# Router rows transposed by DMA instead of TensorE in a graph-attention and mixture-of-experts kernel

### What is the reference?

```python
def gnn(f, adj):                         # f = layernorm(x)
    output, q, k = f @ weight, f @ wq, f @ wk
    alpha = relu(q @ k.T) * (adj != 0)
    return softmax(alpha, axis=1) @ output
def ffn(x2):                             # x2 = layernorm(x), 8192 rows
    top, idx = top_k(x2 @ Wg, 2)         # 8 experts
    p = softmax(top)
    return sum(p[c] * (relu(x2 @ W1[idx[c]]) @ W2[idx[c]]) for c in (0, 1))
x = x + gnn(layernorm(x), adj)
x = x + ffn(layernorm(x))
```

### Which lines change?

Batches 0 to 14: ScalarE writes the high half of x2 in float16 (`x2_high`) from the rows in X, and VectorE the low half (`x2_low`) from X2S, both in row order into X2R, which is the memory of XN seen as float16. SyncE then transposes the eight tiles of 128 x 512 by DMA into X2T, which has grown from two tiles to four. `xn_tiles` of the next batch waits until all eight have landed, since it writes the same memory. The four `logits` stand behind the last V product. The load of x for the next batch is issued after the first two DMA transposes. GpSimd scatters tiles 0 and 1 of a batch where it scattered all four, and tiles 2 and 3 behind the rows of the following batch. Batch 15 is transposed on TensorE as before (`x2_t_last`, `x2_low_last`). The diff, without the semaphore's declaration and the calls for batch 15:

```diff
@@ -146,7 +146,7 @@
         RL = sb("RL", [P, 2, N], F32)
         EX = sb("EX", [P, 2, N], F32)
         X2S = sb("X2S", [P, 2, JT, WIDE], F32)
-        X2T = sb("X2T", [P, 2, 2 * KT, P], F16)
+        X2T = sb("X2T", [P, JT, 2, KT, P], F16)
         LG = sb("LG", [P, JT, E], F32)
         top = sb("top", [P, JT, E], F32)
...
@@ -338,6 +339,7 @@
         XFT = XN[:, :, :].rearrange("p j d -> p (j d)").bitcast(F16).rearrange(
             "p (b a k n) -> p b a k n", b=2, a=2, k=KT)
         HH = RL[:, :, :].rearrange("p a n -> p (a n)").bitcast(F16).rearrange("p (b a n) -> p b a n", b=2, a=2)
+        X2R = XN[:, :, :].rearrange("p j d -> p (j d)").bitcast(F16).rearrange("p (a j d) -> p a j d", a=2, j=JT)
         YF = [t[:, a, :, :].rearrange("p j n -> p (j n)").bitcast(F32).rearrange("p (s d) -> p s d", s=SUB)
               for t in (XTH, XTL) for a in range(2)]
         HB = [ACC[0], ACC[1]]
@@ -391,9 +393,19 @@
                     sp.dma_start_transpose(MKT[:, :, j * P:(j + 1) * P],
                                            MK[:, j * N:(j + 1) * N]).then_inc(maskt_loaded, 16)
+            def x2_t(r, a, tiles=range(JT)):
+                for j in tiles:
+                    sp.wait_ge((x2t_high, x2t_low)[a], 4 * r + j + 1)
+                    if a == 0 and j == 0 and not (isinstance(r, int) and r == 0):
+                        sp.wait_ge(logits_psum, 4 * r)
+                    settle(sp)
+                    sp.dma_start_transpose(X2T[:, j, a], X2R[:, a, j]).then_inc(x2t_loaded, 16)
+
             def load_x(b, par, first=False):
                 if not first:
                     sp.wait_ge(x2_ready, 4 * (b - 1))
+                    settle(sp)
+                    sp.wait_ge(x2t_high, 4 * (b - 1))
                     settle(sp)
                     sp.wait_ge(x1_stored, 16 * (b - 1))
                     settle(sp)
@@ -450,11 +462,16 @@
                 if not last:
                     load_adj(b + 2)
                 if not (last and par == 1):
+                    load_weights(i + par, 1 - par, b + 1)
                     if not (isinstance(b, int) and b == 0):
+                        x2_t(b - 1, 0, (0, 1))
                         load_x(b + 1, 1 - par)
-                    load_weights(i + par, 1 - par, b + 1)
+                        x2_t(b - 1, 0, (2, 3))
+                        x2_t(b - 1, 1)
                     mask_t(b + 1)
                 if last and par == 1:
+                    x2_t(b - 1, 0)
+                    x2_t(b - 1, 1)
                     sp.wait_ge(x2_ready, 4 * (B - 1))
                     sp.wait_ge(x1_stored, 16 * (B - 1))
@@ -555,19 +572,19 @@
                 pool.wait_ge(ln2_scale, 2 * (r + 1))
                 if not isinstance(r, int) or r >= 2:
                     pool.wait_ge(rows_scattered[par], 2 * JT * 16 * turn)
-                    pool.wait_ge(x2t_psum, 4 * (r - 1))
+                    pool.wait_ge(x2t_low, 4 * (r - 1))
                 settle(pool)
                 for j in range(JT):
                     pool.tensor_scalar(X2S[:, par, j, 0:D], Xt(par, j), rr[:, 1, j:j + 1], nb[:, 1, j:j + 1],
                                        ALU.mult, ALU.add).then_inc(x2_ready, 1)
-            def scatter(r, par):
+            def scatter(r, par, tiles=range(JT)):
                 pool.wait_ge(slot_ready, 2 * (r + 1))
                 settle(pool)
                 pool.wait_ge(gate_steps, 6 * (r + 1))
                 settle(pool)
-                for j in range(JT):
+                for j in tiles:
                     for c in range(2):
                         pool.indirect_dma_start(
                             out=sorted_x[c], out_offset=bass.IndirectOffsetOnAxis(ap=slot[:, par, j, c:c + 1], axis=0),
@@ -580,10 +597,14 @@
                 if not static or b > 0:
                     layernorm_scale(r, 1)
                     rows(r, 1 - par, i - 1 + par)
+                if not static or b > 1:
+                    scatter(r - 1, par, (2, 3))
                 if not (last and par == 1):
                     layernorm_scale(b + 1, 0)
                 if not static or b > 0:
-                    scatter(r, 1 - par)
+                    scatter(r, 1 - par, (0, 1))
+                if last and par == 1:
+                    scatter(r, 1 - par, (2, 3))
             graph(0, 0)
             graph(0, 1)
@@ -652,10 +673,10 @@
                 act.wait_ge(ln1_scale, 2 * (b + 1))
                 for j in tiles:
-                    if j == 0 and not isinstance(b, int):
+                    if j == 0 and (not isinstance(b, int) or b > 0):
                         act.wait_ge(xnt_psum, 4 * b)
-                    elif j == 0 and b > 0:
-                        act.wait_ge(xnt_psum, 4 * b)
+                        if not isinstance(b, int) or b > 1:
+                            act.wait_ge(x2t_loaded, 2 * JT * 16 * (b - 1))
                     act.activation(XN[:, j, :], Xt(par, j), ACT.Identity, scale=rr[:, 0, j:j + 1],
                                    bias=nb[:, 0, j:j + 1]).then_inc(xn_ready, 1)
 
@@ -665,11 +686,18 @@
                     act.activation(XTH[:, par, :, j * P:(j + 1) * P],
                                    TX[j % 2][:, :].rearrange("p (k n) -> p k n", k=KT), ACT.Copy).then_inc(xnt_high, 1)
-            def x2_t(r, j):
-                act.wait_ge(x2t_psum, 4 * r + j + 1)
-                if not isinstance(r, int) or r > 0 or j >= 2:
-                    act.wait_ge(logits_psum, 4 * r + j - 1)
-                act.activation(X2T[:, j % 2, 0:KT, :], TX[j % 2][:, :].rearrange("p (k n) -> p k n", k=KT),
+            def x2_high(r, par):
+
+                act.wait_ge(ln2_scale, 2 * (r + 1))
+                for j in range(JT):
+                    act.activation(X2R[:, 0, j, :], Xt(par, j), ACT.Identity, scale=rr[:, 1, j:j + 1],
+                                   bias=nb[:, 1, j:j + 1]).then_inc(x2t_high, 1)
+
+            def x2_t_last(j):
+                act.wait_ge(x2t_psum, j + 1)
+                if j == 0:
+                    act.wait_ge(logits_psum, 4 * (B - 1))
+                act.activation(X2T[:, j, 0], TX[j % 2][:, :].rearrange("p (k n) -> p k n", k=KT),
                                ACT.Copy).then_inc(x2t_high, 1)
             def gate(r):
@@ -724,19 +752,15 @@
                     act.activation(PR[:, 0, j, :], EX[:, j % 2, :], ACT.Copy, scale=srs[:, j:j + 1]).then_inc(prob_high, 1)
                 routed = not isinstance(b, int) or b > 0
+                if routed:
+                    x2_high(b - 1, 1 - par)
                 relu(0)
                 relu(1)
                 for j in range(JT):
-                    if j == JT - 1 and routed:
-                        x2_t(b - 1, 0)
-                        x2_t(b - 1, 1)
                     exp_and_high(j)
                     if j + 2 < JT:
                         relu(j + 2)
                 for j in range(JT):
-                    if j == 2 and routed:
-                        x2_t(b - 1, 2)
-                        x2_t(b - 1, 3)
                     if j == 3 and front:
                         xn_tiles(b + 1, 1 - par)
                     act.wait_ge(v_psum, 4 * b + j + 1)
...
@@ -894,10 +918,17 @@
                                       TX[j % 2][:, :].rearrange("p (k n) -> p k n", k=KT),
                                       XTH[:, par, :, j * P:(j + 1) * P], ALU.subtract).then_inc(xnt_low, 1)
-            def x2_low(r, j):
+            def x2_low(r, par, j):
                 dve.wait_ge(x2t_high, 4 * r + j + 1)
-                dve.tensor_tensor(X2T[:, j % 2, KT:2 * KT, :], TX[j % 2][:, :].rearrange("p (k n) -> p k n", k=KT),
-                                  X2T[:, j % 2, 0:KT, :], ALU.subtract).then_inc(x2t_low, 1)
+                dve.wait_ge(x2_ready, 4 * r + j + 1)
+                settle(dve)
+                dve.tensor_tensor(X2R[:, 1, j, :], X2S[:, par, j, 0:D], X2R[:, 0, j, :],
+                                  ALU.subtract).then_inc(x2t_low, 1)
+
+            def x2_low_last(j):
+                dve.wait_ge(x2t_high, 4 * (B - 1) + j + 1)
+                dve.tensor_tensor(X2T[:, j, 1], TX[j % 2][:, :].rearrange("p (k n) -> p k n", k=KT),
+                                  X2T[:, j, 0], ALU.subtract).then_inc(x2t_low, 1)
             for t in range(1, 8, 2):
                 dve.wait_ge(wt_transposed, t + 1)
@@ -1193,23 +1224,23 @@
                     dve.scalar_tensor_tensor(out=PR[:, 1, j, :], in0=EX[:, j % 2, :], scalar=srs[:, j:j + 1],
                                              in1=PR[:, 0, j, :], op0=ALU.mult, op1=ALU.subtract).then_inc(prob_low_ready, 1)
+                if routed:
+                    x2_low(b - 1, 1 - par, 0)
                 masked_max(0)
                 masked_max(1)
-                for j in range(JT):
-                    if j == JT - 1 and routed:
-                        x2_low(b - 1, 0)
-                        x2_low(b - 1, 1)
+                if routed:
+                    x2_low(b - 1, 1 - par, 1)
```

(69 more changed lines are left out.)

### What did one profiled run look like?

The page is one execution under the profiler, slowest core; times in us unless marked ns, Lnnn a source line. Parts: engine busy times, 40 slices in busy tenths (PEclk is TensorE's granted clock), DMA queues, the critical chain, the costliest instruction groups (busy, mean ns, idle before and its releaser), DMA issues. The chain is left out here.

```text
span 1305.3 us, 24120 instructions
## 1 busy us (share of the span) xinstructions
PE 1215.6 (93%) x7816; PEld 707.5 (54%) x7816; DVE 799.1 (61%) x2238; ACT 510.3 (39%) x902; POOL 502.0 (38%) x536
## 2 busy tenths in 40 slices
PE   7879999999999999999999997895999999699995
PEld 4334445445445445445444544563777777477773
DVE  4646677677677678667767766675444444244442
ACT  3425345335435434534533532332333333233331
POOL 1001423432441441442342243572455446454454
PEclk9989999999999999999999999997999999799998
DMA  7113434533532532533443223595888879688886
GB/s 258 54 37 105 159 101 131 183 108 102 191 117 82 195 131 78 181 143 107 140 179 106 74 99 132 183 198 132 164 169 177 174 164 205 137 179 173 171 165 81
DMA packets 119795, 184.91 MB, mean 142 GB/s; under 512 B 42400, under 2 KB 46496, under 8 KB 119712
## 3 DMA queue, kind: packets, MB, share of 16 engines
q1 hardware_dynamic: 88032, 108.14, 27.0%
q0 software_dynamic: 31680, 75.65, 26.1%
HBM read 82.95 MB, written 92.41 MB: 134 GB/s over the span
## 5 line engine op out<-in xcount | busy, mean ns | idle before, releaser
L572 POOL DMA_INDIRECT sorted_x<-X2S,slot x128 | 124.9, 976 | 256.3 <-DVE X2S L881 207.0
L1352 PE MATMUL ACC<-XN,W1H 128*128 128x256 f16 (+1 forms) x1440 | 195.1, 253 | 2.8 <-DVE XN L958 2.8
L1352 PE MATMUL ACC<-VV,PR 128*128 128x512 f16 x768 | 176.6, 381 | 0.4
L1352 PE MATMUL ACC<-XN,W1L 128*128 128x256 f16 (+1 forms) x720 | 166.3, 252 | 0.0
L1352 PE MATMUL ACC<-XTH,WM 128*128 128x512 f16 x512 | 156.2, 382 | 3.9 <-DVE WM L952 3.9
L614 POOL DMA_INDIRECT out_dram<-XTH,token x72 | 112.2, 1559 | 121.4 <-DVE XTH L1285 108.3
L1352 PE MATMUL ACC<-WV,XTH 128*128 128x512 f16 x512 | 152.3, 379 | 0.0
L1352 PE MATMUL ACC<-TT,XTH 128*128 128x512 f16 x512 | 152.3, 379 | 0.0
L614 POOL DMA_INDIRECT out_dram<-XTL,token x68 | 105.8, 1556 | 99.0 <-DVE XTL L1285 76.7
L1352 PEld LDWEIGHTS ACC<-XN,W1H 128*128 x1440 | 129.9, 99 | 14.1 <-issue 3.2
L705 ACT ACTIVATE TT<-ACC 128x512 f16<-128x512 f32 x64 | 38.2, 597 | 227.9 <-PE ACC L1352 227.9
(11 more groups left out here) (231 smaller groups left out, 2129.3 us busy)
## 6 DMA issues: line engine op xcount, KB each, us to landing
XBUF<-sorted_x SPq DMA_DIRECT2D x50, 528.0 KB, 4.3
XBUF<-in_x_dram SPq DMA_DIRECT2D x16, 1024.0 KB, 5.5
ADJ<-in_adj_dram SPq DMA_DIRECT2D x16, 1024.0 KB, 5.3
out_dram<-XBUF SPq DMA_DIRECT2D x16, 1024.0 KB, 5.0
XBUF<-sorted_x SPq DMA_DIRECT2D x40, 264.0 KB, 4.0
wraw<-in_L_ffn_W_dram SPq DMA_DIRECT2D x16, 512.0 KB, 6.3
sorted_x<-X2S,slot POOLq DMA_INDIRECT x128, 3.6
out_dram<-XTH,token POOLq DMA_INDIRECT x72, 5.9
```

Source lines behind the costliest of these rows:

```text
L572: pool.indirect_dma_start(out=sorted_x[c], out_offset=bass.IndirectOffsetOnAxis(ap=slot[:, par, j, c:c + 1], axis=0), in_=X2S[:, par, j, : ...
L1352: last = pe.matmul(bank, left(a, k), right(c, k), start=(k == 0 and n == 0), stop=(k == whole - 1 and n == 2))
```

### How long did it take before?

| | |
|---|---|
| time, median of 3 (lowest to highest) | 1306.35 us (1306.08 to 1308.22) |
| the profiled execution: its time, its span | 1307.38 us, 1305.3 us |
| TensorE matmuls busy, share of the span | 1215.6 us, 93% |
| VectorE | 799.1 us, 61% |
| ScalarE | 510.3 us, 39% |
| GpSimd | 502.0 us, 38% |
| DMA transposes of the mask (MKT from MK) | 64, median 2.5 us from issue to landing |

### Did it help?

The kernel now needs 2.1% more time.

The changed kernel takes 1334.53 us (median of 4, 1332.57 to 1335.57) against 1306.74 us for the kernel before (median of 4): 1.0209 times as long, interval 1.0192 to 1.0227, or 27.8 us more. TensorE in it waits longer for XN in each of 14 batches, and behind each of these waits it works for some microseconds at half its clock.

A forecast was written before the change was run, and what follows sets the result against it. Each attention batch was taken to be as long as the chain from first scores to XN: 0.8 us more over 14 batches, 11 us, less 1.5 us in batch 15, about 10 us more. Forecast 1317 us, range 1302 to 1334.

The forecast's parts named there:

- TensorE can't use the 2.0 us that it is spared: Attention batches: transposes of XN reached about 2.0 us sooner, but the saving becomes waiting, about 3.4 us a batch.
- The chain from the first scores through the softmax and the statistics to XN sets the length of a batch, and gets 0.8 us longer: Attention batches: three low halves add 1.8 us to the chain, two removed before its last link save 1.0 us.
- about 10 us more: Whole kernel: 0.8 us a batch over 14 batches, 11 us, less some 1.5 us in batch 15.
- Three low halves at 0.6 us each have no room on VectorE: VectorE's softmax, behind the second to fourth masked maximum: no idle time, so three times 0.6 us is charged.
- Batch 15, which waits for no next XN, gets some 1.5 us shorter: Last attention batch: no next XN to wait for, so some 1.5 us comes off the added time.
- The DMA transposes land before they matter: End of each attention batch: the eight DMA transposes should land some us before XN needs its buffer.
- The clock falls in TensorE's longer wait: TensorE's wait for XN: a clock fall in every batch would cost some 2 us each, the range's upper side.
- The other side: added halves in gaps, 1291 us: VectorE's softmax: halves fall into gaps, chain 1.0 us shorter in 14 batches, about 1291 us; faster was given 0.16.

### Why was the prediction wrong?

The kernel took 1334.53 us where 1317 us was forecast. The main cause of the measured 27.8 us: in 14 batches TensorE waits 3.0 us for the normalised rows XN of the next batch in place of 0.6 us, and its granted clock falls to 0.50 in that wait and stays low for some 3 to 5 us after it. With 20 transposes of a constant put into the wait, the clock stayed at 1.00 and the kernel took 1316.25 us: 18.3 us are the clock, 9.4 us what is left, the longer chain to XN, in which VectorE now makes three low halves of x2 (0.69 us each) ahead of the reciprocals of the softmax. With these taken out of the chain as well, it took 1288.94 us.

- **TensorE can't use the 2.0 us that it is spared.** Right. It is spared two groups of eight transposes a batch, and the wait for XN takes them up: 0.56 us became 3.00 us, where 3.4 us was forecast. The 2.0 us were a little too much: they added the durations of the two groups, 1.04 and 1.07 us, but from the start of each to the start of what followed it took 0.87 and 0.91 us (493.08 to 493.95, 499.54 to 500.45).
- **The chain from the first scores through the softmax and the statistics to XN sets the length of a batch, and gets 0.8 us longer.** Right. The statistics begin 13.53 us after the first relu, where it was 12.89 us: 0.64 us. By the periods at full clock it is 0.8 us a batch (48.1 against 47.3 us). At full clock the whole change costs 9.4 us, and "about 10 us more" was the sum.
- **Three low halves at 0.6 us each have no room on VectorE.** Right. Each stood 0.61 us ahead of a reciprocal for which ScalarE was waiting. With all four ahead of the first masked maximum the kernel took 1306.54 us, 28.0 us less than with three of them in the chain; and three other operations of 0.69 us in the same place made the kernel before 26.7 us slower, with no DMA transposes.
- **Batch 15, which waits for no next XN, gets some 1.5 us shorter.** Right: 44.03 us from store to store, where it was 45.35 us.
- **The DMA transposes land before they matter.** Right. They took a median of 4.4 us to land where the mask's take 2.5 us, but it was GpSimd's scale that released XN, at least some 3 us after the last of them had landed in the batch looked at. In one batch of the 14 the logits waited 0.58 us for them, and the wait for XN behind was that much shorter (2.47 us).
- **The clock falls in TensorE's longer wait: "some 2 us each, the upper side of my range".** This is the step that failed. The fall was priced, but it had no term in the sum of the likeliest case, and it came in all 14 batches, at 1.3 us each (18.3 over 14; by turns about 2.0 and 0.8 us). With 18.3 us in the sum the forecast would have been 1335 us. The upper side of the range did not hold it either: 14 falls at 2 us are 28 us, and 1317 and 28 are 1345 us, where the range ended at 1334. No row stood behind the 2 us. The row that was read for the fall, a clock of 0.90 in a stretch of 5 us with no product at all, was only its beginning, and the next 5 us of the kernel before stand at 0.50. Other waits of the same trace, among the experts, went both ways (lines of TensorE's timeline with its wait in brackets, and the windows behind the waits, where the granted clock is the third number from the end):

```profile
815.00:820.00 5.00, 4.51 (x15) 2.72 (x16) 1.52 (x4) 1.19 (x2) 2.69 (x4) 0.50 0.08 20
...
869.92 1.16 PE L1430 MATMUL TX<-ident,XBUF 128*128 128x128 f32 x8 [2.98 <-DVE XN L958]
870.00:875.00 5.00, 5.00 (x39) 3.83 (x40) 4.57 (x10) 1.73 (x3) 2.96 (x3) 1.00 0.62 159
...
911.80 1.16 PE L1430 MATMUL TX<-ident,XBUF 128*128 128x128 f32 x8 [2.33 <-DVE XN L958]
913.00:915.00 2.00, 2.00 (x12) 1.34 (x11) 1.93 (x6) 0.59 (x2) 0.71 (x1) 0.50 0.00 0
```

After waits of 5.87 us (ended at 815.49) and 2.33 us the clock stood at 0.50, after one of 2.98 us at 1.00. So the trace of the kernel before could not settle whether 3.4 us of waiting lowers the clock, but it was reason enough to give a fall a share of the sum.
- **The other side: added halves in gaps, 1291 us.** In the place that the change gives them, ahead of the reciprocals, there are no gaps. VectorE's gaps, 0.79 us in each row tile, stand behind the reciprocals, and no run put the halves there. But with the halves ahead of the softmax and the wait filled, both costs gone, the kernel took 1288.94 us. That this is close to 1291 us is partly luck: the halves were placed otherwise, and the wait was filled.

### What carries over to other kernels?

Work taken off the busiest engine is a gain only as far as what it waits for next comes sooner; before moving work, find the chain that ends that wait, and place the moved work beside it, not in it (28 us here, for the same four operations in another place). And TensorE's idle time can have a second price: where a change turns its work into waiting, look at the granted clock after waits of that length in the same trace. Where they went both ways, as here, give the fall a share of the sum, and settle it with one run that fills the wait. Until the chain is shortened, useless transposes in the wait can be worth their place (1334.5 to 1316.3 us here).

### What did the runs show of the hardware that was not expected?

In the changed kernel with the low halves ahead of the softmax, a single wait of 1.15 to 1.63 us, with eight narrow groups of logits before it and eight transposes behind it, was followed by a fall of the clock in 12 of 14 batches. In two batches it was not (waits of 1.40 and 1.43 us). In the attention stages waits of 0.6 to 1.0 us never lowered it. Nor did the waits of 1.0 to 1.4 us in the kernel before with a longer chain; they have only four of those narrow groups ahead of them, and shorter waits for X2T some 8 us earlier. One batch of each, first with the low halves ahead (clock falls), then with the longer chain (clock stays):

```profile
222.00 1.37 PE L1406 MATMUL TX<-ident,XN 128*128 128x128 f32 x8 [1.15 <-ACT XN L680]
224.00:226.00 2.00, 2.00 (x6) 0.73 (x5) 1.43 (x3) 1.50 (x4) 0.00 (x0) 0.50 0.03 8
...
130.08 1.36 PE L1386 MATMUL TX<-ident,XN 128*128 128x128 f32 x8 [1.39 <-ACT XN L660]
132.00:134.00 2.00, 1.98 (x10) 0.63 (x8) 1.34 (x3) 1.59 (x4) 0.00 (x0) 1.00 0.00 0
```

Whether the logits in one piece ahead of the wait have a part in the fall is not shown; no run split them. With the low halves ahead, the windows behind such a wait, in a batch where the clock fell and in one where it did not:

```profile
462.00:464.00 2.00, 2.00 (x7) 0.70 (x5) 0.79 (x2) 2.00 (x4) 0.00 (x0) 0.54 0.00 0
464.00:466.00 2.00, 2.00 (x7) 0.80 (x6) 1.71 (x9) 0.14 (x1) 0.00 (x0) 0.61 0.00 0
...
510.00:512.00 2.00, 1.98 (x10) 0.73 (x9) 1.13 (x2) 1.80 (x4) 0.00 (x0) 1.00 0.02 3
512.00:514.00 2.00, 2.00 (x15) 1.25 (x13) 1.71 (x14) 0.00 (x0) 0.00 (x0) 1.00 0.00 0
```

What tells these two batches apart was not found. And float32 transposes of a constant, whose results nothing reads, were enough to hold the clock at 1.00 through the wait.
